# Second attention: the rotary step on VectorE stands behind the maxima of a step's fourth score tile in place of the third

## The diff under test

In VectorE's list, in steps with `p % 4` of 0 or 1, `begin_rope` is issued behind `row_max(p, 3)` in place of `row_max(p, 2)`. The instructions are the same, and the other engines' lists are untouched.

```diff
@@ -1337,7 +1337,7 @@
                         row_max(p, q)
                     if q == 1 and p % 2 == 1 and 0 <= u - 3 < UNITS:
                         out_rows(u - 3)
-                    if q == 2 and p % 4 < 2 and 0 <= c < CHUNKS:
+                    if q == 3 and p % 4 < 2 and 0 <= c < CHUNKS:
                         begin_rope(c, p % 4)
                 if p % 2 == 1 and 0 <= u < UNITS:
                     split_tops(u)
```

## What the kernel has to compute

```python
def _L1_attn_ref(x, wq, wk, wv, wo):
    def proj(w):
        y = jnp.einsum('btc,dc->btd', x, w)
        return y.reshape(B, T, n_head, h).transpose(0, 2, 1, 3)
    q, k, v = (proj(wq), proj(wk), proj(wv))
    sin, cos = _rope_tables(T, h, x.dtype)
    q = _apply_rope(q, sin, cos)      # x * cos + rot * sin
    k = _apply_rope(k, sin, cos)
    scores = jnp.einsum('bnth,bnsh->bnts', q, k) * (1.0 / math.sqrt(h))
    causal = jnp.tril(jnp.ones((T, T), dtype=bool))
    scores = jnp.where(causal, scores, -jnp.inf)
    attn = jax.nn.softmax(scores, axis=-1)
    out = jnp.einsum('bnts,bnsh->bnth', attn, v)
    out = out.transpose(0, 2, 1, 3).reshape(B, T, C)
    return jnp.einsum('btc,dc->btd', out, wo)
# x = x + _L1_attn_ref(_layernorm(x, axis=-1), ...)
```

## Where the time went without the edit

| | before |
|---|---|
| time, median of 3 | 2988.25 us (2983.99 to 3001.87) |
| profiled execution, its own time | 2989.23 us |
| its span in the profile | 2987.5 us |
| mean granted TensorE clock | 0.682 |
| busy PE / PEld | 2063.6 us (69%) / 1213.8 us (41%) |
| busy DVE / ACT / POOL | 1755.8 us (59%) / 1321.0 us (44%) / 1105.6 us (37%) |
| DVE row maxima (L1281), 512 instructions | 241.3 us busy, 163.6 us idle before them |
| first and last score matmul (L1043) start | 2133.2 and 2797.4 us |

### One profiled run, no edit

One profiled execution on the slowest core, in us unless ns is written; L12 is line 12 of the kernel. 1 busy time (PEld: TensorE's weight loads), 2 busy tenths in 40 slices (PEclk: granted clock), 3 DMA queues, 4 the chain that ended last, 5 costly groups with the idle time before them and its releaser, 6 DMA issues. The chain is left out here.

```text
span 2987.5 us, 35806 instructions
## 1 busy us (share of the span) xinstructions
PE 2063.6 (69%) x9194; PEld 1213.8 (41%) x9194; DVE 1755.8 (59%) x6288; ACT 1321.0 (44%) x3567; POOL 1105.6 (37%) x1198
## 2 busy tenths in 40 slices
PE   4657752576777667717677658576488978888767
PEld 3536631333333333303333236354254545445345
DVE  4354447877778777887877433544455454554353
ACT  1121118787777787817778211122033333333421
POOL 0002212677757675735757700000233233233100
PEclk9857755555556555655565578687677968878778
DMA  2021111111111111101110100101221222121011
GB/s 76 0 99 59 59 60 39 34 34 34 41 41 45 38 34 47 44 1 38 43 46 21 70 25 0 22 0 67 60 73 55 66 68 66 48 73 55 19 34 44
DMA packets 106093, 132.97 MB, mean 45 GB/s; under 512 B 45480, under 2 KB 45608, under 8 KB 104976
## 3 DMA queue, kind: packets, MB, share of 16 engines
q1 hardware_dynamic: 105872, 130.61, 14.9%
HBM read 90.28 MB, written 40.24 MB: 44 GB/s over the span
## 5 line engine op out<-in xcount | busy, mean ns | idle before, releaser
L2022 ACT ACTIVATE at0l_sgn<-at0l_rest,at0l_state 128x256 bf16<-128x256 f32 (+2 forms) x648 | 390.3, 607 | 29.9 <-DVE at0l_state L2176 16.1
L1936 PE MATMUL at0l_turned<-at0l_q_stack,at0l_k_stack 50*128 50x512 f32 (+3 forms) x512 | 284.4, 555 | 138.2 <-DVEq L2353 71.1
L1281 DVE CUSTOM_DVE_ANT_0 at1l_s<-at1l_s,at1l_causal 128x128 f32<-128x128 f32 (+3 forms) x512 | 241.3, 516 | 163.6 <-PE at1l_s L1043 158.2
L1917 PE MATMUL at0l_s<-at0l_k_new,at0l_q_new 48*128 48x128 f32 (+3 forms) x512 | 218.5, 600 | 164.5 <-DVE at0l_top L2131 145.6
L2022 ACT ACTIVATE at0l_sgn<-x,at0l_state 128x256 bf16<-128x256 f32 (+2 forms) x504 | 303.6, 606 | 39.2 <-DMA at0l_state<-at_guess_far 24.0
L1175 ACT ACTIVATE at1l_prob<-at1l_turned 128x512 f32<-128x512 f32 (+1 forms) x384 | 180.8, 523 | 258.7 <-PE at1l_turned L1057 258.0
L2036 ACT ACTIVATE at0l_prob<-at0l_turned 128x512 f32<-128x512 f32 (+1 forms) x384 | 183.7, 514 | 230.8 <-PE at0l_turned L1943 228.3
L2084 POOL TENSOR_TENSOR at0l_below<-at0l_rest,at0l_above 128x256 f32<-128x256 f32 (+2 forms) x216 | 195.0, 912 | 230.8 <-DVE at0l_above L2208 230.6
L2096 POOL TENSOR_SCALAR at0l_drop<-at0l_rest,at0l_thr 128x256 bf16<-128x256 f32 (+2 forms) x216 | 264.0, 1238 | 29.8 <-DVE at0l_thr L2235 29.8
L2214 DVE MAX8 at0l_next<-at0l_below 128x8 f32<-128x256 f32 (+2 forms) x384 | 211.2, 553 | 25.8 <-POOL at0l_below L2084 25.8
L2084 POOL TENSOR_TENSOR at0l_below<-x,at0l_above 128x256 f32<-128x256 f32 (+1 forms) x168 | 151.4, 912 | 200.5 <-DVE at0l_above L2208 200.3
(11 more groups left out here) (596 smaller groups left out, 4648.8 us busy)
## 6 DMA issues: line engine op xcount, KB each, us to landing
at1l_qk_far<-at1l_roped SPq DMA_DIRECT2D x32, 512.0 KB, 3.0
at0l_q_new<-at_qk_far SPq DMA_DIRECT2D x192, 64.0 KB, 2.2
at0l_q_stack<-at_qk_far SPq DMA_DIRECT2D x192, 64.0 KB
at1l_q_stack<-at1l_qk_far SPq DMA_DIRECT2D x192, 64.0 KB, 2.3
at1l_k_stack<-at1l_qk_far SPq DMA_DIRECT2D x192, 64.0 KB, 2.2
at_qk_far<-at0p_roped SPq DMA_DIRECT2D x20, 512.0 KB, 2.8
at0l_k_new<-at_qk_far SPq DMA_DIRECT2D x192, 32.0 KB, 1.8
at0l_k_stack<-at_qk_far SPq DMA_DIRECT2D x192, 32.0 KB
```

Of the source, the lines that this page charges most:

```text
L1281: dve.tensor_tensor_reduce(s[k % 3][:, 0:w], s[k % 3][:, 0:w], causal[:, S - w:S], 1.0, 3 * NEG, ALU.add, ALU.max, top[:, p // 2 % 2, j, q ...
L1917: last = pe.matmul(s[b][:, 0:w], q_new[row:row + STACKED, 2 * (u % 2) + pair % 2, t * P:w], k_new[row:row + STACKED, u % 2, 0:w], start=Tr ...
L1936: pe.matmul(bank[:, at:at + (TB - key) * P], k_st[row:row + ROWS, u % 2, key * P:(key + 1) * P], q_st[row:row + ROWS, 2 * (u % 2) + pair % ...
L2022: act.activation(sgn[:, n % 3, 0:w], kept_scores(g, h, t), ACT.Sign, scale=-1.0, bias=state[g % 2][:, MID, col:col + 1], accum_out=signs[: ...
```

## Expected

The prediction took TensorE to set the pace mostly in the second attention, waiting 77.9 us for VectorE's row maxima. It summed 2988 + 12 (VectorE's later start) + 6 (late loads) = 3006 us and predicted 3004 us, range 2980 to 3022.

## On the chip

Run time went up by 0.71%.

The changed kernel takes 3013.8 us (median of 6 runs, 3012.42 to 3017.43), the kernel of before 2991.07 us in its 6 runs beside and before them. The ratio is 1.0071, 95% interval [1.0051, 1.0092]: slower by 0.7%, 22.7 us by the medians.

A forecast was written before the change was run, and what follows sets the result against it.

The forecast's parts named there:

- lost start of VectorE: Second attention: VectorE starts the rotary step 0.57 us later, TensorE runs free about 0.55 us later at 22 places: 12 us slower.
- late loads: GpSimd's half begins 1.3 us later, delaying store, 12 loads and the maxima's reload; over 8 to 15 chunks about 6 us.
- The trade itself: At a rotary step, TensorE's first wait for row maxima shrinks by 0.9 us and its second grows by more.
- That VectorE's work takes the same time in either order: The sum of VectorE's work in a rotary step, up to the next step's first maxima, is the same in either order.
- The other side: Earlier release of the score banks saves TensorE 0.9 us at each of 22 places, the second wait absorbed: 2968 us.

## Review

### Why the prediction was right in its direction, and wrong in two of its terms

The forecast was 3004 us, slower within 1%, from a sum of 3006: 12 us for a lost start of VectorE and 6 us for late loads. Measured were 3013.8 us, 22.7 over before (ratio 1.0071, [1.0051, 1.0092]).

**The main cause** is that the change hands the rotary step to GpSimd about 1 us later: GpSimd's half ended 8.15 us behind the projection in place of 7.11. When only the signal to GpSimd was moved, and VectorE's own part of the rotary step left in its old place, the kernel took 3004.1 us where it took 2986.95 without it; the full change took 3011.48 us there (in all three the rounding of the row maxima was written as a reduce). So 17 of 24.5 us came without VectorE's lost start. The late signal costs in two ways. Behind GpSimd's half stand the store, 12 loads and the reload of the maxima, and TensorE was already waiting for that reload; and GpSimd's product now holds up VectorE. In the changed kernel's loop TensorE's waits for the loads grew from 9.9 to 21.2 us and those for VectorE from 77.9 to 88.4 us, 21.8 of the 23.4 us by which it idled longer.

**The loads, priced at 6 us,** are the mis-sized term. With only the loads made late by two spare loads, the kernel of before took 3000.55 us (ratio 1.0036 [1.0020, 1.0051]), 9.8 us more, with nearly the changed kernel's waits for loads (19.6 us in all). With 10 loads in place of 12 for each unit of two pairs of heads the changed kernel fell by 16.0 us and the old one by only 3.0. So some 10 to 13 of the 23 us go with the late loads. The chain was seen, with 1.3 us of lateness (the reload came 1.0 us later), but TensorE's own lateness was set off against it, and a wait was expected to grow by 0.75 us in 8 to 15 chunks; that is 6 to 11 us, and the lowest was taken. The waits for the reload did grow by no more than 7.1 us. What the sum left out is the stacked k: TensorE waited for it once before, 1.0 us, and 6 times after, 5.2 us. In the changed order, with 10 loads a unit, a further 0.65 us of lateness raised the waits for loads by 14 us.

**VectorE's part, priced at 12 us,** came near the 10.5 us by which TensorE's waits for it grew, but by another mechanism than the prediction gave, so that its nearness is in part luck. The trade itself was as forecast: in the rotary step that was read in both timelines the first wait fell from 1.76 to 0.80 us and the second grew from 0.74 to 2.75 us. VectorE began 0.56 us later, as forecast, but 0.2 us of that came back in shorter gaps, so the lost start gave only about 0.3 us of that step's 1.05 us, not 0.55. The other 0.72 us were not in the sum: GpSimd's product now starts at the moment in which VectorE rounds the maxima, and that instruction of 16 columns lasts until the product has ended, 1.24 us where it was 0.52. That VectorE's work takes the same time in either order was the step that failed: its split of the maxima took 27.7 us in place of 18.5. With the maxima split ahead of the rotary step the rounding took 0.24 us at most, and TensorE waited 9.0 us less for VectorE (83.4 against 92.4 us, with 10 loads a unit). The kernel as a whole got slower by that, 3009.84 against 2997.83 us, as the loads came later again. In the old order with 10 loads the wait for VectorE is 79.6 us, so some 4 of the 13 us between the orders are left to the lost start. No run has the lost start alone.

The Trainium skill, SBUF — State Buffer, section "Who interferes with whom", says that a copy or cast of VectorE can take the port pair it shares with GpSimd, that an instruction of VectorE with two SBUF inputs contends with GpSimd's reads, that a tensor_reduce never does on trn2, and that whoever is second blocks until the first has ended. The traces agree: the cast took 1.24 us and ended 0.03 us behind GpSimd's product; written as a tensor_reduce it took 0.18 us, and the subtraction behind it, with two SBUF inputs, took up to 1.02 us instead. Putting a reduce in its place gained only 2 us (3011.48 against 3013.8 us), as the hold-up passed to the next instruction.

**The other side**, a gain of 20 us through the earlier release of the score banks, did not come: the earlier release is there (0.96 us less in the first wait), and all of it and more is waited for again at the next wait, which ends 3.8 us later, for the next step's first maxima.

**What stays open.** The time isn't the sum of the waits alone. TensorE's busy time in the loop varied from 577 to 594 us between the profiles of these kernels, at granted clocks of 0.80 to 0.77, and it isn't shown what sets the clock. With GpSimd's product with the sines left out TensorE idled for 8.7 us more than in the old order with the product (both with the reduce), and the kernel was only 3.9 us slower; in that profile TensorE was busy for 6.2 us less. With the two spare loads TensorE idled for only 5.9 us more and was busy for 7.2 us more, where the kernel took 9.8 us more. How the 22.7 us divide between late loads, hold-up and lost start is therefore known to several us at best.

### What to carry to other kernels

Before an operation is moved a few microseconds back on an engine that seems to have room, follow what it releases to the end of the chain, also through a DMA queue that issues in order; if the last engine waits at that end already, lateness is paid there and at places that didn't wait before: here 1.0 us of it in each of 16 passes cost about 10 us. Then look at what the released engine will run beside: moving VectorE's work moves GpSimd's too, and a tiny copy can be held up for the length of a GpSimd instruction. An earlier release of a buffer was worth nothing here, as the same engine owed the next buffer soon after; compare the second wait, not only the first.

### What the runs showed of the hardware that was not expected

- A rounding copy of 128x16 on VectorE took 0.17 to 0.24 us away from GpSimd's products, and 1.23 to 1.27 us when GpSimd's 128x512 product of 1.26 us had just begun; in each of these it ended 0.03 us behind the product. Before the change it began 0.8 us into the product, took 0.51 to 0.52 us, and ended just as close behind it. A reduce in its place took 0.18 us, but then the 128x16 subtraction of two SBUF tiles took 0.97 to 1.02 us.
- Two short loads issued ahead on one queue (about 1.0 us for the pair, as the reload went from 15.54 to 16.52 us behind the projection) cost the whole kernel 9.8 us over 16 passes.
